# Cross-attention in two layers: one ring of four PSUM banks, an order of its own for each engine, and scores and exponentials head by head

## What was changed

Each stage's steps on each engine are now a list of their own, sorted by a place in tile periods (`CROSS_PLACES`), over all 32 tiles without loops. The banks of preparation and attention become one ring of four. The keys are stored without the zero blocks; a head's scores are a product over its 32 rows, written to bank `S_BANK + h` for head h of each group. VectorE takes the maxima and multiplies them by -SCALE; it no longer subtracts them from the scores. ScalarE takes the exponential of each head from PSUM with that shift. The loops of the stages a and m are unrolled in the program as well. Code that is only renamed, the loads and the checks of the order are left out.

```diff
-            with eng.Fori(0, CHUNKS - 1) as it:
+            for it in range(0, CHUNKS - 1):
                 body(it, False)
             body(CHUNKS - 1, True)
...
             for c in range(KC):
                 dve.wait_ge(filled, 2 * KC + c + 1)
-                for h in range(GROUP):
-                    r = slice(h * DH, (h + 1) * DH)
-                    out = kblk[r, :, c, h * CTX:(h + 1) * CTX]
-                    src = psum[r, c, 0:BATCH * CTX].rearrange("p (b n) -> p b n", b=BATCH)
...
+                out = keys[:, :, c, :]
+                src = psum[:, c, 0:BATCH * CTX].rearrange("p (b n) -> p b n", b=BATCH)
...
+CROSS_PLACES = {
+    True: {
+        "pe": {"scores": (0, 0), "pT": (2.03, 0.01), "pv": (2.91, 0), "out": (3.78, 0), "turn": (-3.05, 0.14),
+               "q": (-2.18, 0.65), "out0": (-6.32, 0.53)},
+        "act": {"exp": (0.71, 0.04), "pT": (2.25, 0.01), "pv": (3.13, 0), "turn": (-2.83, 0.14), "q": (-1.9, 0.65),
+                "split": (-7.94, 0)},
+        "dve": {"scores": (0.35, 0), "soft": (1.39, 0), "pv": (3.06, 0), "out": (4.04, 0), "turn": (-2.76, 0.14),
+                "split": (-7.08, 0), "out0": (-6.18, 0.53), "n1": (-5.74, 0.53), "n2": (-5.03, 0.53)},
+        "pool": {"soft": (1.15, 0), "n1": (-5.85, 0.53)},
+        "sp": {"load_oT": (-10.98, 0), "load_xin": (-8.49, 0), "store": (7.14, 0)},
+    },
+    False: {
+        "pe": {"scores": (0, 0), "pT": (2.28, 0.01), "pv": (2.85, 0), "out": (3.63, 0), "turn": (-3.57, 0.09),
+               "q": (-2.53, 0.49)},
+        "act": {"exp": (0.67, 0.04), "pT": (2.42, 0.01), "pv": (2.99, 0), "turn": (-3.43, 0.09),
+                "q": (-2.14, 0.49)},
+        "dve": {"scores": (0.07, 0), "soft": (1.2, 0), "pv": (2.94, 0), "out": (3.94, 0), "turn": (-3.73, 0.09),
+                "n2_out": (5.44, 0)},
+        "pool": {"soft": (0.69, 0), "residual": (2.19, 0), "out": (3.36, 0)},
+        "sp": {"load_x": (-11.36, 0), "store": (8.54, 0), "load_y": (0.64, 0)},
+    },
+}
+def cross_order(first):
+    def in_order(places):
+        events = []
+        for kind, (place, step) in places.items():
+            for i in range(BATCH * CHUNKS if kind in BY_HALF else BATCH * CHUNKS * TILES):
+                for j in range(KC if kind in BY_PART else 1):
+                    events.append((i * (TILES if kind in BY_HALF else 1) + place + step * j, kind, i, j))
+        return [event[1:] for event in sorted(events)]
+    return {engine: in_order(places) for engine, places in CROSS_PLACES[first].items()}
...
-        RING = 2
-        PREP_BANKS, ATT_BANKS, S_BANK = 0, RING, 2 * RING
+        RING, S_BANK = 4, 4
...
+        def bank_of(e):
+            return psum[:, slot[e] % RING, :]
...
-            with eng.Fori(0, CHUNKS - 1) as it:
-                body(it, False)
-            body(CHUNKS - 1, True)
...
+            for e in order["pe"]:
+                kind, i, j = e
+                if kind == "scores":
+                    s, t = divmod(i, TILES)
+                    if t == 0:
+                        pe.wait_ge(*read[("q", s, KC - 1)])
+                    past(pe, exped, KC * i)
+                    for c in range(KC):
+                        for h in range(GROUP):
+                            r = slice(h * DH, (h + 1) * DH)
+                            last = pe.matmul(psum[:, S_BANK + h, c * CTX:(c + 1) * CTX], qT[s % 2][r, c, t * P:(t + 1) * P],
+                                             keys[r, s % 2, c, :], start=True, stop=True)
+                    last.then_inc(scores_filled, 1)
+                    continue
+                n, bank = slot[e], bank_of(e)
+                if n >= RING:
+                    pe.wait_ge(*read[ring[n - RING]])
...
-                    pe.wait_ge(scores_emptied.sem, scores_emptied.at(it, i))
-                    for c in range(KC):
-                        last = pe.matmul(psum[:, S_BANK + c, 0:GW], qT[s][:, c, t * P:(t + 1) * P],
-                                         kblk[:, s, c, :], start=True, stop=True)
-                    last.then_inc(scores_filled.sem, 1)
...
+                if kind == "exp":
+                    act.wait_ge(shift_made, i + 1)
+                    for h in range(GROUP):
+                        head = j * GROUP + h
+                        last = act.activation(probs[i % PBUF][:, head, :], psum[:, S_BANK + h, j * CTX:(j + 1) * CTX],
+                                              ACT.Exp, bias=shift[:, head:head + 1], scale=SCALE)
+                    last.then_inc(exped, 1)
+                    continue
...
-                    act.wait_ge(scores_emptied.sem, scores_emptied.at(it, i + 1))
-                    act.activation(probs[i % 3][:], probs[i % 3][:], ACT.Exp, scale=SCALE).then_inc(exped.sem, 1)
...
+                elif kind == "scores":
+                    dve.wait_ge(scores_filled, i + 1)
+                    scores = psum[:, S_BANK:S_BANK + GROUP, 0:KC * CTX].rearrange("p h (g n) -> p h g n", g=KC)
+                    by_head = row_max[:].rearrange("p (g h) -> p h g", g=KC)
+                    soft.link(dve.tensor_reduce(by_head, scores, AX.X, ALU.max))
+                    soft.settle()
+                    dve.tensor_scalar(shift[:], row_max[:], -SCALE, None, ALU.mult).then_inc(shift_made, 1)
...
-                    dve.tensor_tensor(probs[i % 3][:].rearrange("p (g h) n -> p g h n", g=KC), scores,
-                                      by_head.unsqueeze(3).to_broadcast([P, KC, GROUP, CTX]),
-                                      ALU.subtract).then_inc(scores_emptied.sem, 1)
```

More of the change, by code:

```diff
@@ L1030, in was_read @@
[L1030 to L1034, removed]
+        RING, S_BANK = 4, 4
+        order = cross_order(first)
+        VECTOR_READS, SCALAR_READS = ("out0", "turn", "pv", "out"), ("q", "pT")
+        ring = [e for e in order["pe"] if e[0] in VECTOR_READS + SCALAR_READS]
@@ new lines, in cross_attention, with nth @@
+        slot = {e: n for n, e in enumerate(ring)}
+        filled, read_by_vector, read_by_scalar = sem("filled"), sem("read_by_vector"), sem("read_by_scalar")
+        read = {e: (read_by_vector, n + 1) for n, e in enumerate([e for e in order["dve"] if e[0] in VECTOR_READS])}
+        read.update({e: (read_by_scalar, n + 1) for n, e in enumerate([e for e in order["act"] if e[0] in SCALAR_READS])})
+        def nth(engine, kind):
+            return {e[1:]: n for n, e in enumerate([e for e in order[engine] if e[0] == kind])}
@@ new lines, in cross_attention, with before @@
+        turn_nth = nth("act", "turn")
+        norm_nth = nth("dve", "n1" if first else "out")
+        norm_end_nth = nth("dve", "n2" if first else "n2_out")
+        def bank_of(e):
+            return psum[:, slot[e] % RING, :]
+        def before(engine, a, b):
+            if a in order[engine] and b in order[engine]:
+                assert order[engine].index(a) < order[engine].index(b), (engine, a, b)
+        for T in range(N):
+            before("pe", ("pT", T - PBUF, KC - 1), ("scores", T, 0))
+            before("act", ("pv", T - 1, 0), ("pT", T, 0))
+            before("pe", ("out", T - 2, 0), ("pv", T, 0))
@@ new lines, in cross_attention @@
+        for h in range(HALVES):
+            before("act", ("q", h - 2, KC - 1), ("split", h, 0))
+            before("act", ("q", h - 2, KC - 1), ("turn", h, 0))
+            before("pe", ("out0", h, KC - 1), ("turn", h, 0))
+            before("pe", ("scores", (h - 1) * TILES - 1, 0), ("q", h, 0))
+            for t in range(TILES):
+                before("dve", ("out", (h - XBUF) * TILES + t, 0), ("out0", h, t))
+                before("dve", ("n2", h - 1, t), ("n1", h, t))
+                before("dve", ("n2_out", (h - 1) * TILES + t, 0), ("out", h * TILES + t, 0))
@@ L1036, in cross_attention @@
+        turn_hi, pv_hi = sem("turn_hi"), sem("pv_hi")
         if first:
[L1037 to L1043 removed]
@@ L1044, in cross_attention @@
[L1044 to L1050, removed]
+            oT_loaded, xin_loaded, oT_hi, oT_lo = sem("oT_loaded"), sem("xin_loaded"), sem("oT_hi"), sem("oT_lo")
+        else:
+            x_loaded, y_loaded = [sem(f"x_loaded{i}") for i in range(2)], [sem(f"y_loaded{i}") for i in range(2)]
+            residual = sem("residual")
@@ L1051, in cross_attention @@
+        norm_steps, veps_made, rstd_made, normed = sem("norm_steps"), sem("veps_made"), sem("rstd_made"), sem("normed")
+        scores_filled, shift_made, exped = sem("scores_filled"), sem("shift_made"), sem("exped")
+        soft_steps, inverted, probs_made = sem("soft_steps"), sem("inverted"), sem("probs_made")
+        stored = [sem(f"stored{i}") for i in range(YBUF)]
+        params = sem("params")
         N_PARAMS = len(vectors) + (0 if first else 1)
         block = ctx.enter_context(nc.Block())
-        PREPARING = ("split", "out0", "turn", "q")
@@ L1056, in cross_attention @@
[L1056 to L1066, removed]
@@ L1068, in is_prep, with past @@
-        def is_prep(e):
```

(186 more changed lines are left out.)

286 lines of the change are left out of this document (54 added, 232 removed).

## The program it belongs to

```python
# layer 0
q = ln(x, g_sa, b_sa)
q = q + mha(q, q, q, sa_wq, sa_wk, sa_wv, sa_wo)      # 2048 keys
q = ln(q, g_qca, b_qca)
k, v = ln(ctx, g_kca, b_kca), ln(ctx, g_vca, b_vca)
q = q + mha(q, k, v, ca_wq, ca_wk, ca_wv, ca_wo)      # 77 keys
h = relu(ln(q, g_out, b_out) @ ffn_w1.T + b1) @ ffn_w2.T + b2
x = q + h
# layer 1
Q, K, V = x @ Wq.T + bq, ctx @ Wk.T + bk, ctx @ Wv.T + bv   # 77 keys
o = softmax(Q K^T / sqrt(32)) V                             # per head
x = ln(o @ W_o.T + b_o + x)
```

## Where the time went without the edit

| | |
|---|---|
| median of 3 runs | 3954.55 us (3950.14 to 3957.28) |
| profiled execution, its own time | 3953.24 us |
| its span | 3951.4 us |
| TensorE busy | 3638.8 us (92%) |
| VectorE busy | 2420.2 us (61%) |
| ScalarE busy | 1604.7 us (41%) |
| GpSimd busy | 1976.6 us (50%) |
| mean granted clock of TensorE | 0.966 |

### Profiler output for the unedited kernel

One profiled execution on the slowest core, in us unless ns is written; L12 is line 12 of the kernel. 1 busy time (PEld: TensorE's weight loads), 2 busy tenths in 40 slices (PEclk: granted clock), 3 DMA queues, 4 the chain that ended last, 5 costly groups with the idle time before them and its releaser, 6 DMA issues. The chain is left out here.

```text
span 3951.4 us, 51919 instructions
## 1 busy us (share of the span) xinstructions
PE 3638.8 (92%) x19968; PEld 2370.6 (60%) x19968; DVE 2420.2 (61%) x3817; ACT 1604.7 (41%) x2905; POOL 1976.6 (50%) x557
## 2 busy tenths in 40 slices
PE   7997999999999999999995799886999999968887
PEld 6883444444444444444442577764888888856665
DVE  5546777777777777777752565654434443236666
ACT  2211666666666666666663233333211111123433
POOL 0002999999999999999994122211000100013233
PEclk9996999999999999999997899998999999989999
DMA  5545102020202012020002110102200000031111
GB/s 208 205 189 132 28 15 65 20 65 22 65 16 61 22 34 54 15 65 20 22 6 93 45 65 32 53 22 78 80 22 22 22 21 22 11 130 56 42 52 43
DMA packets 115665, 221.09 MB, mean 56 GB/s; under 512 B 5725, under 2 KB 22109, under 8 KB 112402
## 3 DMA queue, kind: packets, MB, share of 16 engines
q1 hardware_dynamic: 110962, 209.59, 17.1%
q10 hardware_dynamic: 4512, 8.91, 0.7%
HBM read 134.08 MB, written 83.89 MB: 55 GB/s over the span
## 5 line engine op out<-in xcount | busy, mean ns | idle before, releaser
L546 POOL TENSOR_TENSOR b_added<-b_added,b_probs 128x2048 f32<-128x2048 f32 x320 | 1467.0, 4584 | 62.3 <-ACT b_probs L712 24.7
L725 DVE TENSOR_REDUCE b_part_max<-b_psum 128x1 f32<-128x512 f32 x2048 | 1253.3, 682 | 387.5 <-PE b_psum L613 382.5
L712 ACT ACTIVATE b_probs<-b_psum 128x512 f32<-128x512 f32 x2048 | 1043.3, 617 | 670.6 <-PE b_psum L628 657.2
L613 PE MATMUL b_psum<-b_k_stack,b_q_stack 96*128 96x512 f32 x2048 | 886.5, 440 | 46.1 <-DMA b_k_stack<-k_hi_scratch 26.4
L628 PE MATMUL b_psum<-b_q_stack,b_k_stack 98*128 98x512 f32 x2048 | 796.2, 408 | 6.7 <-ACT b_probs L712 3.8
L613 PEld LDWEIGHTS b_psum<-b_k_stack,b_q_stack 96*128 96x128 f32 x2048 | 393.8, 192 | 447.8 <-DVE b_part_max L725 193.3
L638 PE MATMUL b_psum<-b_probs,b_v 128*32 128x512 f32 x4096 | 506.7, 601 | 0.0
L628 PEld LDWEIGHTS b_psum<-b_q_stack,b_k_stack 98*128 98x128 f32 x2048 | 387.1, 189 | 164.7 <-ACT b_probs L712 124.4
L1601 ACT ACTIVATE m_relu<-m_psum,m_b 128x512 f32<-128x512 f32 x128 | 88.3, 690 | 542.7 <-PE m_psum L115 535.5
L1514 POOL TENSOR_TENSOR m_rstd<-m_veps,minus_half 128x4 f32<-128x4 f32 x8 | 11.6, 1447 | 572.7 <-DVE m_veps L1629 572.7
L1660 DVE CAST m_hidden_hi<-m_relu 128x512 fp32r<-128x512 f32 x128 | 54.4, 425 | 346.5 <-ACT m_relu L1601 346.5
(11 more groups left out here) (209 smaller groups left out, 5300.0 us busy)
## 6 DMA issues: line engine op xcount, KB each, us to landing
b_q_stack<-q_hi_scratch SPq DMA_DIRECT2D x64, 256.0 KB, 4.4
b_k_stack<-k_hi_scratch SPq DMA_DIRECT2D x16, 1024.0 KB, 13.1
a_xin<-x ACTq DMA_DIRECT2D x8, 1024.0 KB, 9.4
xn_scratch<-a_xn SPq DMA_DIRECT2D x8, 1024.0 KB, 6.1
q_hi_scratch<-a_qThi SPq DMA_DIRECT2D x8, 1024.0 KB, 4.0
q_lo_scratch<-a_qTlo SPq DMA_DIRECT2D x8, 1024.0 KB, 6.1
k_hi_scratch<-a_kThi SPq DMA_DIRECT2D x8, 1024.0 KB, 4.2
k_lo_scratch<-a_kTlo SPq DMA_DIRECT2D x8, 1024.0 KB, 8.8
```

The costliest lines, as they stand in the source:

```text
L546: pool.tensor_tensor(total, first_term, probs[g % PBUF][:], ALU.add).then_inc(adds, 1)
L613: pe.matmul(psum[:, UNIT_BANKS + n % UB, :], qst[s % QBUF][0:STACK, h, t * P:(t + 1) * P], kst[b][0:STACK, h, c * 512:(c + 1) * 512], star ...
L712: act.activation(probs[g % PBUF][:, h, :], psum[:, SCORE_BANKS + n % SB, :], ACT.Exp, scale=SCALE).then_inc(exped, 1)
L725: dve.tensor_reduce(part_max[s % 2][:, u // CHUNKS, u % CHUNKS:u % CHUNKS + 1], psum[:, UNIT_BANKS + n % UB, :], AX.X, ALU.max).then_inc(u ...
```

## Timing with the edit

Run time went down by 4.6%.

The changed kernel takes 3771.74 us (median of 4 runs, 3769.47 to 3775.3) where the kernel before took 3954.3 us (4 runs): ratio 0.954, 95% interval [0.9523, 0.9556], 182.6 us less. The forecast was 3825 us, 3765 to 3900.

A forecast was written before the change was run, and what follows sets the result against it. TensorE was taken to set the pace in both cross-attentions; 3954.55 us less 64 (cheaper scores), 60 (idle time) and 5 (key copies) gave about 3825 us, range 3765 to 3900.

The forecast's parts named there:

- Row groups overlap: Scores of a tile: four groups of 32 rows overlap like the weighted sums; 2.33 us becomes about 1.0, taken as 1.3.
- 64 us from cheaper products: Scores on TensorE in both cross-attentions: 1.0 us less on each of 64 tiles, 64 us.
- 60 us of idle time back: TensorE idle 108 and 72 us in two cross-attention stretches; order over 32 tiles and four shared banks return 60 us.
- the draining between loop iterations: Cross-attention loops: each iteration of eight tiles drains before the next scores start; given for the 60 us of idle time.
- Exponentials lie off TensorE's path: ScalarE, per tile: sixteen exponentials take 3.5 us where one took 1.23, fitting in a period of 12 to 18 us.
- VectorE loses its subtraction: VectorE, per tile: the subtraction of 1.44 us goes; no gain in kernel time was put on it.
- Four wide key copies, 5 us: Key preparation: four wide key copies in place of sixteen narrow ones give some 5 us.

## Looking back

### Why the prediction was right, and where its steps failed

The time lay in the forecast range (3771.7 us against 3825, 3765 to 3900) and on the forecast side, but 53 us below the forecast and 7 us above the range's lower end, and the reasoning got there as a sum of terms that are not independent. The idle time to be won back was put at 60 us, where the order and the ring brought 128.5; the cheaper products at 64 us, where they brought 32.1; the exponentials with the lost subtraction at nothing, where they brought 21.9. The misses partly cancel, so that the time lies in the range is in part luck.

**The main cause of the measured 4.6% is the order of its own for each engine, with the one ring of four banks.** With the old scores left in place, these two took the kernel from 3954.3 to 3825.8 us: in the two cross-attention stages TensorE's idle time fell from 171.1 to 91.0 us and its busy time, for the same products, from 869.2 to 825.9. Writing the loops out, which came with them, is worth nothing (3955.8 us, ratio 1.0002 [0.9992, 1.0011]); a third buffer of x in the first stage and of the row sums came with them too and was not measured by itself. The scores by head add 54.1 us on top of the new order, 32.1 of it by the products and 21.9 by the exponentials with the head's maximum as shift. In the old order the same head-by-head work made the kernel slower, 4088.9 us.

**Row groups overlap: right, and a little better than said.** The forecast took 1.3 us for the scores of a tile, between 1.0 and 1.7; they take 1.13 us in the trace for 32 records, and 2.33 before. The columns streamed are as many as before (32 of 77, 8 of 308, so 2464), so by an estimate from these rows about two of the four row groups' products ran at a time. The Trainium skill, "TensorE: Matmul & The Clock Gate", Part 3 on row and column tiling, says that products with 32 contraction rows in distinct row groups run concurrently; the trace agrees, with half the time for as many columns.

**"64 us from cheaper products": the size was wrong as a term of its own.** The forecast took 1.0 us off each of 64 tiles and off the kernel's time. The products' group did lose 83.3 us, 157.5 to 74.2. What that is worth depends on the rest: with the products alone changed, the old order gave 4.9 us (3949.4 us, ratio 0.9984 [0.9974, 0.9993] to the kernel before beside it, which is 3 to 10 us) and the new one 32.1 us. In the old order TensorE handed the time back as idle time (27.3 us more in the two stages) and by a lower granted clock (0.93 and 0.96 down to 0.90 and 0.91), at which its transposes took 164.5 instead of 151.5 us. Busy time on the engine that is the busiest was counted as time won. This is the first step that failed; the second is the idle time.

**"60 us of idle time back": the right place, but too small, and mostly not for the reason given.** Idle time of TensorE in the two stages fell from 171.1 to 97.0 us, 74.1 us, and the order brought more than idle time: transposes of the scaled rows, which stood in pieces in the old list and now run as one piece of 16, took 133.1 us for 151.5. The forecast named the draining between loop iterations as the reason. In the trace of the kernel before, the six stretches from the last scores of an iteration to the first of the next hold 34.2 us of TensorE's 171.1 us of idle time; those from one tile's scores to the next inside the iterations hold 59.5, and 77 lie ahead of the first scores and behind the last of a stage. With the new order and the old scores, the first two together are down to 23 us and the last is 68. So draining can account for at most 34 of some 80 us; the rest are short waits inside the iterations and at the stages' ends. Both the order and the ring have a part in it, as far as runs with the scores by head show: with the new order but two pairs of banks, in lists made for the ring, the kernel takes 3866.9 us, 95.2 us more than with the ring; with two pairs and the old order it takes 4088.9, 222.0 us more again. The ring in the old order, and two pairs under the new order with the old scores, were not run.

**"Exponentials lie off TensorE's path": right in the new order only.** Their length was right (3.57 us a tile measured, 3.5 forecast), and in the changed kernel TensorE waited 13.0 us for them. In the old order it waited 94.3 us (53.4 and 40.9), the granted clock fell to 0.84, and with their shift they cost 139.5 us (4088.9 - 3949.4) against one subtraction and one exponential. The forecast compared their length with a tile's period and did not ask where they stand in ScalarE's list; that the score banks are held longer it named, without a price. With one list for all engines they started on average 3.0 us after their shift was ready (4.9 us in one tile looked at, behind a copy that waited for a late transpose), for 0.8 us in the changed kernel; the shift itself took 0.99 us for 0.17, beside GpSimd; and the next scores wait for the last exponential, where before they waited only for VectorE's subtraction. How the 139.5 us divide among these was not run. The Trainium skill, "TensorEngine Tiling (Array Packing)", PSUM Bottleneck, says that once tiling has sped up TensorE, reading PSUM out may become the bottleneck. The runs agree in part: in the old order TensorE waited 94.3 us for ScalarE to read the scores out in sixteen pieces, but with the same tiled products read out by VectorE it waited 2.4 us for it ahead of the scores, so tiling alone did not bring that wait.

**"VectorE loses its subtraction": right, and worth more than said.** The forecast gave it no value. With the subtraction and one exponential in the new order the kernel took 3793.7 us, 21.9 us more; VectorE was busy 648.8 us in the two stages for 562.8, and in the second stage TensorE waited 11.5 us for the rows that GpSimd scales, against 0.2 us in the changed kernel. The changed kernel had other waits in turn, 13.0 us for exponentials; in all TensorE's idle time was 10.4 us less and its busy time 12.4 us less. This fits a shorter list on VectorE; the places in the lists were made for the other durations, and the two were not told apart.

**"Four wide key copies, 5 us": too large.** From the first product of the context keys to the first transpose of the second cross-attention it went from 28.5 to 26.9 us, and the first stage began 0.5 us earlier, some 2 us in all.

### What to carry to other kernels

On engines that run their lists in order, price a cheaper operation together with the place of each step in each list and the banks it needs: the same cheaper products (some 80 us less in their group) were worth 5 us in one order and 32 us in another. When a step gets longer on a helper engine (here 1.2 to 3.6 us), look at what stands ahead of it in its list and who waits for its end, not only whether it fits in the period. Try an order of its own for each engine, and judge cheaper work in the order in which it will run. Try one shared ring of banks: splitting four banks into two pairs, under lists made for the ring, cost 95 us here.

### What the runs showed of the hardware

**Idle time was followed by a lower clock.** The same 32 records of scores took 1.13 us at a granted clock of 1.00 (2.4 GHz) and 2.01 us where it was at its lower level (1.2 GHz). In the run with all scores by head in the old order, TensorE was busy for 0.07 us between 2518 and 2520 us, and between 2520 and 2522 us the granted clock left 1.00; the stretch from 2520 to 2530 us had it busy for 5.09 of 10 us at a mean granted clock of 0.57, and the level lasted into the next:

```profile
2510.00:2520.00 10.00, 7.26 (x57) 5.34 (x56) 7.15 (x13) 3.14 (x16) 0.99 (x1) 1.00 0.49 165
2520.00:2530.00 10.00, 5.09 (x48) 4.12 (x48) 7.91 (x13) 3.14 (x9) 3.23 (x2) 0.57 0.48 154
2530.00:2540.00 10.00, 6.82 (x52) 6.11 (x53) 4.04 (x5) 4.91 (x18) 2.25 (x1) 0.57 0.00 0
```

**VectorE is slower beside GpSimd.** In the changed kernel an operation of VectorE on two SBUF inputs took 1.89 us while GpSimd was scaling the rows, and 0.74 us when it was not:

```profile
2404.34 2.25 POOL L1104 TENSOR_TENSOR d_probs<-d_probs,d_row_inv 128x1232 f32<-128x1232 f32 x1 [6.13 <-DVE d_row_inv L1252]
2405.25 1.89 DVE L1214 SCALAR_TENSOR_TENSOR d_x<-d_x,d_mv,d_vec 128x512 f32<-128x512 f32 x1
...
2411.94 0.74 DVE L1214 SCALAR_TENSOR_TENSOR d_x<-d_x,d_mv,d_vec 128x512 f32<-128x512 f32 x1
```

Its mean in the second stage went from 742 to 1089 ns. In the two stages of the changed kernel, 13 of its 64 instances start while GpSimd is at such a long operation and take 1.87 to 4.98 us; the others take 0.74 us, as do all 64 of the kernel before, where none does. The Trainium skill, "SBUF — State Buffer", Who interferes with whom, says that a VectorE instruction with two SBUF inputs contends with a GpSimd instruction that reads SBUF; the trace agrees. An operation with one small SBUF input (the shift, 128x16) was slower too: in the old order with the scores by head, 56 of 64 started during a long operation of GpSimd and took 0.51 to 4.00 us, the others 0.17. What either costs the kernel was not measured.

**Short activations follow one another closely.** Sixteen exponentials of 128x77 out of PSUM, each with a column of shifts, took 3.51 us in a row, 0.22 us each, though one record lasts 373 ns on average.
